# Neighbourhood attention: the head-sum and the spreading of probabilities, rewritten for TensorE

## What was changed

Scores: the stationary operand is now `head_wide` (16 columns of `head_of` and 16 of zeros), and the product of 512 tokens moves. Four offsets share a PSUM bank, each in its own group of 32 output partitions, so that there are 4 banks' worth per sequence (`PCH`), in two banks taken in turn. ScalarE copies each to SBUF, and TensorE turns it back to tokens on partitions by matmuls with columns of the identity. Probabilities: they are scaled by 4096 in the reciprocal, ScalarE writes a high fp16 part, GpSimd subtracts to get a low fp16 part, TensorE transposes both as fp16 (16 transposes instead of 8), ScalarE makes four copies instead of two, and `spread` becomes one fp16 matrix whose 32 rows add both parts. `project(11)` and `project(12)` now come ahead of these transposes. Some tiles are allocated earlier and shared; `spread` takes the value 1/4096 and VectorE makes its fp16 form once.

```diff
+    PER = P // (2 * HEADS)
+    PCH = -(-K // PER)
+    P_UP = 4096.0
...
+        head_wide = sb("head_wide", [P, 2 * HEADS])
+        gram = sb("gram", [P, NT + 2, NEXP, NEXP // 2 + 3])
         spread = sb("spread", [P, P // HEADS, P])
+        spread_16 = sb("spread_16", [P, P], F16)
+        ident_16 = sb("ident_16", [P, 2, P], F16)
...
-                nc.gpsimd.affine_select(out=sv, in_=sv, compare_op=ALU.not_equal, fill=1.0, base=0,
+                nc.gpsimd.affine_select(out=sv, in_=sv, compare_op=ALU.not_equal, fill=1.0 / P_UP, base=0,
...
-        pT = [carve(L), carve(L)]
+        pT = carve(PCH, L // 2).bitcast(F16)
+        history = sb("history", [P, CH, 2, SP_T, B], F16)
+        p_parts = history[:, :, :, :, :].rearrange("p c s t b -> p (c s t b)")[:, 0:TPS * K * 2 * HEADS].rearrange(
+            "p (t k s h) -> p t k s h", t=TPS, s=2, h=HEADS)
         att = carve(TPS, C)
+        scores_T = gram[:, :, :, :].rearrange("p a e s -> p (a e s)")[:, 0:2 * L].rearrange("p (n l) -> p n l", n=2)
...
+        PT_ORDER = (0, 2, 3, 1)
+        BACK_AT_J = {3: (0,), 5: (1,), 7: (2, 3)}
+
+        def group_of(i):
+
+            return min(PER, K - i * PER), psum[:, PT_BANK if i % 2 == 0 else T_BANK, :]
+
+        def parts_of(i):
+
+            return p_parts[:, :, :, i, :].rearrange("p t k h -> p (t k) h")
+
+        def p_turned(i):
+
+            rows = min(P, (K - i * PER) * 2 * HEADS)
+            bank = psum[0:rows, PT_BANK if i < 2 else T_BANK, :].bitcast(F16)
+            return rows, bank[:, i % 2 * L:(i % 2 + 1) * L]
...
+                        nc.vector.tensor_scalar(total[:, :, :], total[:, :, :], 1.0 / P_UP, None, ALU.mult)
...
+                    if not has_s and not has_v and not has_c:
+                        nc.vector.memset(head_wide[:, HEADS:], 0.0).then_inc(spread_set, 1)
+                        nc.vector.tensor_copy(head_wide[:, 0:HEADS], head_of[:, :]).then_inc(spread_set, 1)
+                        nc.vector.tensor_copy(ident_16[:, 1, :], ident[:, :]).then_inc(spread_set, 1)
+                        nc.vector.tensor_reduce(spread_16[:, :], spread[:, :, :].rearrange("p j c -> p c j"), axis=AX_X,
+                                                op=ALU.max).then_inc(spread_set, 1)
...
+                    pool.wait_ge(p_high, b + 1)
+                    nc.gpsimd.tensor_tensor(parts_of(1), probs.rearrange("p t k h -> p (t k) h"), parts_of(0), ALU.subtract).then_inc(p_low, 1)
...
+                    if present(s):
+                        for i in range(PCH):
+                            n, place = group_of(i)
+                            rows = n * 2 * HEADS
+                            act.wait_ge(group_ps, PCH * s + i + 1)
+                            if i >= 2:
+                                act.wait_ge(group_back, (PCH - 2) * s + i - 1)
+                            nc.scalar.copy(scores_T[0:rows, i % 2, :], place[0:rows, :]).then_inc(group_read, 1)
...
-                        act.wait_ge(pT_ps, s + 1)
-                        nc.scalar.copy(pT[0], psum[:, PT_BANK, :])
-                        nc.scalar.copy(pT[1][0:WIN - P, :], psum[0:WIN - P, T_BANK, :]).then_inc(pT_done, 1)
+                        act.wait_ge(probs_done, s + 1)
+                        nc.scalar.copy(parts_of(0), probs.rearrange("p t k h -> p (t k) h")).then_inc(p_high, 1)
+                        for n, i in enumerate(PT_ORDER):
+                            rows, place = p_turned(i)
+                            act.wait_ge(pT_ps, 2 * s + (1 if n == 0 else 2))
+                            nc.scalar.copy(pT[0:rows, i, :], place).then_inc(pT_done, 1)
...
+                        i, at = j // PER, j % PER * 2 * HEADS
+                        n, place = group_of(i)
+                        if j == 0 and not has_v:
+                            pe.wait_ge(spread_set, 2)
+                        if i >= 2 and j % PER == 0:
+                            pe.wait_ge(group_read, PCH * s + i - 1)
+                        last = nc.tensor.matmul(place[at:at + 2 * HEADS, :], head_wide[:, :], att_prod[:, j, :], start=True, stop=True)
+                        if j % PER == n - 1:
+                            last.then_inc(group_ps, 1)
...
+                    def turn_back(i):
+
+                        n, _ = group_of(i)
+                        rows = n * 2 * HEADS
+                        pe.wait_ge(group_read, PCH * s + i + 1)
+                        picks = ident[0:rows, 0:rows].rearrange("p (k a) -> p k a", a=2 * HEADS)[:, :, 0:HEADS]
                         for t in range(TPS):
-                            last = nc.tensor.matmul(score_v[:, t, j * HEADS:(j + 1) * HEADS],
-                                                    att_prod[:, j, t * P:(t + 1) * P], head_of[:, :],
-                                                    start=True, stop=True)
-                        if j == K - 1:
+                            last = nc.tensor.matmul(score_v[:, t, i * PER * HEADS:(i * PER + n) * HEADS],
+                                                    scores_T[0:rows, i % 2, t * P:(t + 1) * P], picks, start=True, stop=True)
+                        if i < PCH - 2:
+                            last.then_inc(group_back, 1)
+                        if i == PCH - 1:
                             last.then_inc(score_ps, 1)
...
-                            half, rows = (0, P) if j < P // HEADS else (1, WIN - P)
-                            nc.tensor.matmul(psum[:, j % 3, :], spread[0:rows, j % (P // HEADS), :], pT[half][0:rows, :],
+                            rows = slice(j % PER * 2 * HEADS, (j % PER + 1) * 2 * HEADS)
+                            if j == 0 or j == PER:
+                                pe.wait_ge(pT_done, PCH * v + (1 if j == 0 else PCH))
+                            nc.tensor.matmul(psum[:, j % 3, :], spread_16[rows, :], pT[rows, j // PER, :],
                                              start=True, stop=True).then_inc(spread_ps, 1)
...
+                            for i in BACK_AT_J.get(j, ()):
+                                turn_back(i)
...
+                    project(11)
+                    project(12)
                     if has_s:
-                        pe.wait_ge(probs_done, s + 1)
+                        if not has_v:
+                            pe.wait_ge(spread_set, 4)
+                        pe.wait_ge(p_low, s + 1)
                         if present(c):
                             pe.wait_ge(xn2T_done, c + 1)
                         else:
                             pe.wait_ge(qkv_done, 3 * s + 2)
-                        for t in range(TPS):
-                            row = probs[:, t, :, :].rearrange("p k h -> p (k h)")
-                            nc.tensor.transpose(psum[:, PT_BANK, t * P:(t + 1) * P], row[:, 0:P], ident[:, :])
-                            last = nc.tensor.transpose(psum[0:WIN - P, T_BANK, t * P:(t + 1) * P], row[:, P:WIN], ident[:, :])
-                        last.then_inc(pT_ps, 1)
-                    project(11)
-                    project(12)
+                        for i in range(PCH):
+                            rows, place = p_turned(i)
+                            for t in range(TPS):
+                                part = p_parts[:, t, i * PER:min(K, (i + 1) * PER), :, :].rearrange("p k s h -> p (k s h)")
+                                last = nc.tensor.transpose(place[:, t * P:(t + 1) * P], part, ident_16[:, 1, :])
+                            if i % 2:
+                                last.then_inc(pT_ps, 1)
                     if has_s:
-                        pe.wait_ge(pT_done, s + 1)
+                        pe.wait_ge(pT_done, PCH * s + 3)
                     project_in(2)
```

More of the change, by code:

```diff
@@ L286, in sandwich @@
         score_ps = att_sem("score_ps")
+        group_ps = att_sem("group_ps")
+        group_read = att_sem("group_read")
+        group_back = att_sem("group_back")
         shifted = att_sem("shifted")
@@ L289, in sandwich @@
         probs_done = att_sem("probs_done")
+        spread_set = att_sem("spread_set")
+        p_high = att_sem("p_high")
+        p_low = att_sem("p_low")
         pT_ps = att_sem("pT_ps")
@@ L464, in step @@
                         dve.drain()
+                        nc.vector.tensor_scalar(total[:, :, :], total[:, :, :], 1.0 / P_UP, None, ALU.mult)
+                        dve.drain()
                         nc.vector.reciprocal(total[:, :, :], total[:, :, :])
@@ L540, in step @@
                         roots(1, c + 1)
+                    if present(s):
[6 more added lines that the diff above has]
+                            nc.scalar.copy(scores_T[0:rows, i % 2, :], place[0:rows, :]).then_inc(group_read, 1)
+                    if present(c):
                         roots(2, c + 1)
@@ L604, in project @@
                                 last.then_inc(proj_ps, 1)
-                    if has_v:
-                        pe.wait_ge(pT_done, v + 1)
                     spread_key(0)
@@ L692, in sandwich @@
```

(3 more changed lines are left out.)

## The computation

```python
qkv = (x @ qkv_w.T + qkv_b).reshape(B, L, 3, HEADS, HEAD_DIM).transpose(2, 0, 3, 1, 4)
q, k, v = (qkv[0] * SCALE, qkv[1], qkv[2])
...
nbr = ni[:, None] + j[None, :]
bidx = pi[:, None] + j[None, :]
kg = k[:, :, nbr, :]
vg = v[:, :, nbr, :]
attn = jnp.einsum('bhld,bhlkd->bhlk', q, kg) + rpb[:, bidx][None]
attn = jax.nn.softmax(attn, axis=-1)
out = jnp.einsum('bhlk,bhlkd->bhld', attn, vg)
...
x = x + _layernorm(_L0_attn_ref(_layernorm(x, axis=-1), ...), axis=-1)
x = x + _layernorm(_L0_ffn_ref(_layernorm(x, axis=-1), ...), axis=-1)
```

## Where the time went without the edit

| what | from the profile |
|---|---|
| time of the profiled execution, and its span | 3957.01 us, 3954.6 us |
| TensorE busy over the span | 3707.3 us, 94% |
| softmax scaling L467, once per sequence, first and last start | 60.5 and 383.4 us |
| score matmuls L579, records over the span | 832, for 8 x 13 x 4 matmuls |
| VectorE waiting for the spread (L404 <- L590), 60 to 390 us | 44.0 us, 23 times |
| VectorE waiting for the scores (L449 <- L579), 60 to 390 us | 20.4 us, 7 times |
| ScalarE copy of 128x512 fp32 out of PSUM (L554), mean | 586 ns |
| ScalarE exponential over 128x832 (L546), mean | 897 ns |
| transposes of probabilities L649 and L650, per sequence | 4 + 4 |

### Its profile

One profiled execution on the slowest core, in us unless ns is written; L12 is line 12 of the kernel. 1 busy time (PEld: TensorE's weight loads), 2 busy tenths in 40 slices (PEclk: granted clock), 3 DMA queues, 4 the chain that ended last, 5 costly groups with the idle time before them and its releaser, 6 DMA issues. The chain is left out here.

```text
span 3954.6 us, 181284 instructions
## 1 busy us (share of the span) xinstructions
PE 3707.3 (94%) x76368; PEld 2577.0 (65%) x76368; DVE 2978.6 (75%) x14314; ACT 1779.5 (45%) x6279; POOL 351.6 (9%) x654
## 2 busy tenths in 40 slices
PE   6999599999999999999999999999999999999884
PEld 5777466666666666666666666666666666666574
DVE  4878677777777777777777777777777877777655
ACT  1212344444444444444444444444444444444443
POOL 2111000000000000000000000000000000000144
PEclk9979899999999999999999999999999999999897
DMA  6478400000000000000000000000000000000223
GB/s 102 57 103 119 145 8 3 3 6 6 6 6 6 6 6 6 6 6 6 6 6 6 6 6 6 6 6 6 6 6 6 6 6 6 6 6 5 65 65 97
DMA packets 153631, 93.14 MB, mean 24 GB/s; under 512 B 51876, under 2 KB 144804, under 8 KB 152836
## 3 DMA queue, kind: packets, MB, share of 16 engines
q1 hardware_dynamic: 148292, 72.39, 9.5%
q0 software_dynamic: 4544, 9.35, 0.7%
HBM read 48.25 MB, written 33.46 MB: 21 GB/s over the span
## 5 line engine op out<-in xcount | busy, mean ns | idle before, releaser
L1202 PE MATMUL psum<-room,h_parts 128*32 128x384 f16 x65536 | 2824.1, 327 | 64.4 <-DVE h_parts L1331 44.4
L1202 PEld LDWEIGHTS psum<-room,h_parts 128*32 128x32 f16 x65536 | 1864.9, 97 | 961.1 <-DVE h_parts L1331 332.4
L1293 DVE STREAM_TRANSPOSE turned<-psum 128x128 f32<-128x128 f32 x1024 | 311.6, 304 | 528.6 <-PE psum L1202 528.5
L1395 ACT ACTIVATE r_by<-gates 128x32 f32<-128x32 f32 x1024 | 253.5, 248 | 870.6 <-DVE gates L1272 870.6
L1319 DVE TENSOR_TENSOR_SCAN state<-w_by,h_terms 128x128 f32<-128x128 f32 x1024 | 435.0, 425 | 141.4 <-ACT h_terms L1401 1.4
L1404 ACT ACTIVATE h_parts<-state 128x32 f16<-128x32 f32 x1024 | 283.6, 277 | 503.2 <-DVE state L1319 503.2
L810 DVE CUSTOM_DVE_ANT_0 exprT<-routes 128x128 f32<-128x128 f32 x1855 | 478.2, 270 | 3.7 <-PEq L1146 1.6
L1311 DVE TENSOR_TENSOR_SCAN pre_n<-r_by,n_terms 128x96 f32<-128x96 f32 x1024 | 366.1, 358 | 22.7 <-ACT r_by L1395 1.9
L1272 DVE TENSOR_TENSOR gates<-turned 128x32 f32<-128x32 f32 x2048 | 361.6, 177 | 0.0
L1303 DVE STREAM_TRANSPOSE n_terms<-psum 128x128 f32<-128x128 f32 x1024 | 331.5, 324 | 0.0
L1401 ACT ACTIVATE h_terms<-pre_n 128x32 f32<-128x32 f32 x1024 | 269.9, 264 | 120.5 <-DVE pre_n L1311 2.4
(11 more groups left out here) (238 smaller groups left out, 2735.4 us busy)
## 6 DMA issues: line engine op xcount, KB each, us to landing
xs_room<-in_L_ffn_gru_w_hh_dram SPq DMA_DIRECT2D x15, 1536.0 KB, 7.2
pairs_scratch<-zero_row SPq DMA_DIRECT2D x6, 2880.0 KB, 25.5
room<-pairs_scratch SPq DMA_DIRECT2D x78, 64.5 KB, 1.8
bias_win<-xn_scratch SPq DMA_DIRECT2D x64, 64.0 KB, 2.3
room<-outs_scratch SPq DMA_DIRECT2D x32, 128.0 KB, 2.4
room<-in_L_attn_x_dram SPq DMA_DIRECT2D x8, 256.0 KB, 5.4
x_scratch<-room SPq DMA_DIRECT2D x8, 256.0 KB
xn_scratch<-room SPq DMA_DIRECT2D x8, 256.0 KB
```

The lines of the kernel that those rows point to most:

```text
L1202: last = nc.tensor.matmul(psum[32 * j:32 * j + 32, bank_of(k, half), 0:3 * P], h_parts[:, q, c, :], w_hh_s[:, s, half, 4 * c + j, :, :].re ...
L1293: nc.vector.transpose(turned[:, half, 0, :], gate_bank(k, half, 0)).then_inc(r_turned[half], 1)
```

## Expected

TensorE was taken to bound the attention at full clock, with VectorE the bound afterwards. Savings of 21 us over sequences, 5 in the last weighing step and 8 at low clock gave 34 us: 3924 us, range 3902 to 3944.

## Timing with the edit

About level: a run takes 0.49% less time than it did.

The changed kernel takes 3946.62 us (median of 19 runs), the kernel before in the same session 3963.6 us (19 runs). The ratio is 0.9951, 95% interval 0.993 to 0.9972: faster by 0.5%. One run of each kernel, of 11465.39 us before and 5992.9 us after, was slow from end to end and is left out of the ratio.

A forecast was written before the change was run, and what follows sets the result against it.

The forecast's parts named there:

- The step that failed: Attention: TensorE bounds a sequence at full clock; with less of its work VectorE becomes the bound, 43 to about 40 us.
- The spread: Attention loop: the spread matmul in fp16 with 512 columns should take about 0.23 us, saving 8 us per sequence.
- Overlapped scores: Attention loop: the 13 score matmuls overlap in different column groups, taking 3.5 to 6 us instead of 11.1.
- Turning back: After the scores: 16 added matmuls of about 0.21 us return them to tokens on partitions, 3.4 us.
- The high part: Behind the softmax: writing the high fp16 part of the probabilities takes about 0.9 us.
- the subtraction: Behind the softmax: GpSimd makes the low fp16 part in about 2.5 us, from its 1.86 us per 512 products.
- The exposed part of the new chain: Behind the softmax: parts, transposes and copies lengthen the chain; VectorE's other work covers about 6 us, leaving 2 exposed per sequence.
- The last weighing step: The last weighing step of the attention: the change saves about 5 us there.
- The sequence with the low clock: One sequence where the clock fell to 0.68 and took 59.1 us: less TensorE work makes it about 8 us cheaper.
- the first, 21 us: Attention sequences: each falls from 43 to about 40 us, and 7 times 3 is 21 us.
- the second, 5 us: Saving of about 5 us in the last weighing step of the attention.
- the third, 8 us for the low clock: Saving of about 8 us in the one low-clock sequence, through less TensorE work.

## Afterwards

### Why the prediction was wrong

**The gain of the whole came from the clock, and the new form of the scores gave it.** In the traced pair the attention ended 13.1 us earlier, and 12.35 of that came in the one sequence of the kernel before in which TensorE's clock was low for 38 us. With the scores as 52 matmuls of 16 moving columns, TensorE's granted clock fell to 0.50 inside the loop of scores while TensorE was busy without a break: in four of the seven sequences of the kernel before, right behind the first group of these scores, once for 38 us, which made that step 58.99 us, and with the fp16 probabilities added in all seven, there behind at most 0.5 us of idle time, 4059.0 us. With the head matrix stationary and the product moving it never fell there, with the old probabilities (3950.9 us) or the new (3946.6 us), in traces of one run each. The new scores with the old probabilities gain too little for their 10 runs to show it by time alone (ratio 0.9943 to 1.0004); at full clock a sequence is even longer there, 44.50 us. In the changed kernel the clock still fell behind TensorE's waits of some 3 us in the softmax, and such a sequence took 43.35 us; where it fell once more, between probabilities and keys, the sequence took 46.64.

The times agree: of 25 runs of the kernel before in one session, 4 lie at 3941 to 3944 us, 13 at 3955 to 3964, 5 at 3970 to 3977 and 3 at 3986 to 3990, about 15 us apart, as 58.99 less 42.9 would have it for none, one, two or three long falls. The mean granted clock of these runs goes the same way: 0.977 to 0.979 at the second level, 0.973 to 0.975 at the third and 0.969 to 0.970 at the fourth; 38 us at half clock take 0.005 off the mean of a run. At the first level it fits for two runs (0.982) and not for the other two (0.975 and 0.976). That reading of the levels is argued, since one run of the kernel before was traced, and it had one long fall. Of the changed kernel's 19 runs 18 lie at 3940 to 3952 us. By that reading the 17 us gained are about what the long falls cost on average, 32 of them in those 25 runs, and beside the runs of the kernel before that had none, the changed kernel gains nothing. Why the long fall comes in some sequences with 16-column scores and fp32 probabilities, and in all with fp16 ones, stays open.

The Trainium skill, page "TensorE: Matmul & The Clock Gate", section "What's actually happening", has a gate that lets through half of the pulses or all, by how busy the array has been. The trace agrees on the two levels, 0.50 and 1.00, and on the falls behind waits; the falls in the scores came with TensorE's queue busy for 2.00 of 2 us, so here the profile's busy time does not show when the clock will fall.

**The step that failed: that TensorE's busy time sets a sequence, so that with less of it VectorE becomes the bound and a sequence falls from 43 to about 40 us, 21 us in all.** A sequence outside the episodes of low clock took 43.35 us after and 42.91 before. What sets it is neither TensorE's nor VectorE's sum but a serial chain: probabilities, values, keys, scores, softmax. In the changed kernel edits show that; for the kernel before it is read from the trace alone. With three maxima of 1.20 us on VectorE cut to 0.15 each the changed kernel's sequence stayed at 43.34 us. With the low fp16 part of the probabilities already left out, putting their transposes ahead of the last two projections took 1.06 us from the leg between probabilities and values, and the step fell by 1.05. TensorE's relief counts only where it lies on that chain, in the leg from keys to scores: 23.09 us became 20.82. Five turns of the loop there gained 4.0 us (17.7 to 13.7) and the stretch ahead of them 1.7 (1.4 of it in the first three offsets), but 3.4 us came on at the end, since the last scores are now turned back behind one more projection and spread. The leg from probabilities to values grew from 4.52 to 7.00 us and took all of the gain.

**The terms, one by one.** The spread was put at 0.23 us and takes 0.32, so 7 us are saved of 8. Overlapped scores were put at 3.5 to 6 us for 13; they take 0.98 us for two and 1.17 for three, 6.1 for 13: the column groups overlap, but nothing like four at a time. Turning back, 3.4 us, is 3.9 (0.94 twice for 4, and 2.03 for the last 8). TensorE was put at about 30 us a sequence in all and was busy for 35.7. The high part takes 0.89 (0.9 forecast), the subtraction 1.77; it was put at 2.5, though the rate given for it, 1.86 us per 512 products, makes 3.0 for 832. The exposed part of the new chain was put at 2 us and is 2.5, the growth of the leg from probabilities to values: that was sized well, but it was set against a gain that was not there. The last weighing step, 5 us, gave 1.1, from 114.8 to 113.7 us between the last exponential and the recurrence. The sequence with the low clock was put at 8 us, for less TensorE work inside the episode. It gave 12.35 in the traced pair, and not for that reason: the episode itself was gone. By the levels of the times there is more than one such sequence in a mean run.

**The sum.** Forecast 3924 us, 34 less; measured 3946.6, outside the range of 3902 to 3944. The direction was right, but not for the reason that was to carry it. Of its three terms the first, 21 us, did not come, the second, 5 us, gave 1.1, and the third, 8 us for the low clock, held to be a by-product, was too small and carried the result.

### What to carry to other kernels

Where two engines are both nearly full, write down one period of the dependency chain before counting busy time: where each link starts as the one ahead of it ends, only what shortens a link is worth anything, and an instruction moved ahead of another on an in-order engine can become a leg of its own. Look at the granted clock in small windows when a kernel's times come in levels: here a loop with many matmuls of 16 moving columns ran at half clock for 38 us although TensorE was busy without a break, and giving these matmuls another shape was worth more than the time it freed. Take both halves of such a change apart: here the half that alone costs 100 us looks like the larger saving of TensorE time.

### What was not expected of the hardware

- TensorE's clock fell to half and stayed there for 38 us and more with 0.5 us or less of idle time ahead of the fall, in loops with 16-column matmuls, and issuing the 512-column fp16 matmul between them four times instead of once did not bring it back (4139 us against 4059).
- fp32 matmuls of 512 columns in different column groups overlap by less than hoped: 0.98 us for two and 1.17 us for three, where one across the whole width, the fp32 spread, took 0.87 us.
- GpSimd's subtraction (150.34 to 152.11 us) stretched VectorE's four normalisations (from 150.83) to 2.12 us; without it they take 1.12. The Trainium skill, page "Advanced Engine Details and Errata", section "VectorE Performance Modes", says that VectorE's second SBUF port is shared with GpSimd, and that GpSimd's instructions and those of VectorE that use both ports block each other. The trace agrees, at 1.0 us here. These normalisations lie off the chain that sets the step: they end at 152.95 us, and TensorE first uses them at 156.38.
